# Causal attention on one core: four score banks and one masked maximum per row for the first pass, two banks for the second

**Trace summary.** The page is one execution under the profiler, slowest core; times in us unless marked ns, Lnnn a source line. Parts: engine busy times, 40 slices in busy tenths (PEclk is TensorE's granted clock), DMA queues, the critical chain, the costliest instruction groups (busy, mean ns, idle before and its releaser), DMA issues. The chain is left out here.

```text
span 2643.1 us, 42660 instructions
## 1 busy us (share of the span) xinstructions
PE 2345.7 (89%) x14763; PEld 1288.4 (49%) x14763; DVE 1825.4 (69%) x5268; ACT 1469.7 (56%) x3287; POOL 643.9 (24%) x563
## 2 busy tenths in 40 slices
PE   2789999999999999999983999999999969999992
PEld 0334445444454444445432566666666644554451
DVE  3777788787887878877812567676667844566674
ACT  1066666666766666666672466665664224555551
POOL 3100121211203112120212122222222143445413
PEclk9799999999999999999995999999999989999996
DMA  3734353444453453443304000000000012234313
GB/s 91 104 66 73 63 90 66 101 78 87 79 77 80 70 103 68 66 86 54 54 21 119 17 9 17 9 17 9 17 9 9 1 62 75 68 83 102 81 41 84
DMA packets 125718, 159.18 MB, mean 60 GB/s; under 512 B 22658, under 2 KB 83501, under 8 KB 125408
## 3 DMA queue, kind: packets, MB, share of 16 engines
q1 hardware_dynamic: 116288, 141.66, 26.7%
q0 software_dynamic: 9216, 14.78, 2.8%
HBM read 105.18 MB, written 61.74 MB: 63 GB/s over the span
## 5 line engine op out<-in xcount | busy, mean ns | idle before, releaser
L536 ACT ACTIVATE pf<-psT 128x512 f32<-128x512 f32 (+3 forms) x1536 | 671.8, 495 | 373.9 <-PE psT L844 267.9
L626 DVE CUSTOM_DVE_ANT_0 psS<-psS,mask_qk 128x128 f32<-128x128 f32 (+3 forms) x1024 | 495.1, 498 | 206.0 <-PE psS L832 204.7
L832 PE MATMUL psS<-ks,qs 96*128 96x512 bf16 (+3 forms) x1536 | 506.5, 335 | 53.6 <-DMA ks<-part_scratch 24.2
L841 PE MATMUL psT<-qs,ks 99*128 99x512 bf16 (+3 forms) x1536 | 491.5, 329 | 18.0 <-ACT pf L536 14.2
L629 DVE TENSOR_REDUCE m<-psS 128x1 f32<-128x512 f32 x512 | 350.0, 684 | 54.7 <-PE psS L832 53.3
L832 PEld LDWEIGHTS psS<-ks,qs 96*128 96x128 bf16 x1536 | 150.9, 98 | 283.1 <-issue 77.9
L815 PE MATMUL psO<-pf,vx 128*32 128x512 f32 (+3 forms) x3072 | 288.8, 494 | 0.0
L1439 POOL TENSOR_TENSOR l_pn<-l_pr,l_rs 128x1024 f32<-128x1024 f32 x64 | 121.3, 1896 | 549.2 <-DVE l_rs L1636 549.1
L844 PE MATMUL psT<-mask_kq,ident_b 128*128 128x128 bf16 x1024 | 223.6, 220 | 0.0
L841 PEld LDWEIGHTS psT<-qs,ks 99*128 99x128 bf16 x1536 | 150.4, 98 | 137.3 <-ACT pf L536 89.9
L1407 POOL DMA_INDIRECT chosen_scratch<-h_xb,rowT x128 | 127.8, 999 | 121.4 <-DVE h_xb L1797 77.5
(11 more groups left out here) (253 smaller groups left out, 4087.2 us busy)
## 6 DMA issues: line engine op xcount, KB each, us to landing
qs<-part_scratch SPq DMA_DIRECT2D x192, 128.0 KB, 6.8
ks<-part_scratch SPq DMA_DIRECT2D x192, 128.0 KB, 7.3
part_scratch<-qp SPq DMA_DIRECT2D x16, 768.0 KB, 3.6
part_scratch<-kp SPq DMA_DIRECT2D x16, 768.0 KB, 5.2
xin<-in_L_attn_x_dram SPq DMA_DIRECT2D x8, 1024.0 KB, 12.9
xres<-in_L_attn_x_dram SPq DMA_DIRECT2D x8, 1024.0 KB, 15.6
x_scratch<-xn SPq DMA_DIRECT2D x32, 256.0 KB, 2.1
l_xu<-x_scratch SPq DMA_DIRECT2D x16, 512.0 KB, 3.9
```

Source lines behind the costliest of these rows:

```text
L536: act.activation(pf[:, m % RING, h, 0:w], psT[:, n % 3, 0:w], ACT.Exp, scale=SCALE).then_inc(ex, 1)
L626: v.tensor_tensor_reduce(out=psS[:, n % 3, 0:w], in0=psS[:, n % 3, 0:w], in1=mask_qk[:, 512 - w:512], scale=1.0, scalar=-3e38, op0=ALU.add ...
L832: pe.matmul(psS[:, n % 3, 0:w], qs[g1][0:QK_ROWS, i, P * j:P * j + P], ks[g1][0:QK_ROWS, i, a:a + w], start=True, stop=True).then_inc(sc, 1)
L841: last = pe.matmul(psT[:, n % 3, 0:w], ks[hg][:, i, P * j:P * j + P], qs[hg][:, i, a:a + w], start=True, stop=not diag)
```

**Timings so far.**

| | before |
|---|---|
| median of 3 runs | 2644.81 us (2644.53 to 2646.18) |
| the profiled execution's own time | 2644.79 us |
| its span | 2643.1 us |
| TensorE busy over the span | 2345.7 us (89%) |
| VectorE busy | 1825.4 us (69%) |
| ScalarE busy | 1469.7 us (56%) |
| exponentials of the second pass (L536) | 1536, 671.8 us |
| masked maxima (L626) | 1024, 495.1 us, and 143.6 us for reading their accumulators |
| maxima without mask (L629) | 512, 350.0 us |

**Task.**

```python
    qkv = xn @ w_qkv.T + b_qkv
    qkv = qkv.reshape(b, s, 3, NH, HD).transpose(2, 0, 3, 1, 4)
    q, k, v = (qkv[0], qkv[1], qkv[2])
    scores = jnp.einsum('bhqd,bhkd->bhqk', q, k) * scale
    causal = jnp.tril(jnp.ones((s, s), dtype=bool))
    scores = jnp.where(causal[None, None], scores, -jnp.inf)
    probs = jax.nn.softmax(scores / TEMP, axis=-1)
    gate = jax.nn.sigmoid(xn @ w_ent.T + b_ent)
    gate = jnp.clip(gate, 0.1, 2.0)[:, None, None, :, 0]
    probs = probs * gate
    out = jnp.einsum('bhqk,bhkd->bhqd', probs, v)
    ...
    x = _layernorm(x + attn(x), axis=-1)
```

**Change tried.** The first pass gets four banks and the second pass two. A row of up to 512 columns takes the bank of its number; a longer row takes two neighbouring banks, 0 and 1 or 2 and 3 in turn. VectorE does one masked maximum for each row, over both banks for a long row, once the last chunk of the row is there; the maximum without mask (L629) is gone, and the mask is 1024 columns wide instead of 512. TensorE waits for first-pass banks at the first chunk of a row only, by a count of rows. The second pass waits for the exponential two items back.

```diff
-        mask_qk = sb("mask_qk", [P, 512], BF16)
+        mask_qk = sb("mask_qk", [P, S], BF16)
...
-        psS = pb("psS", [P, 3, 512])
-        psT = pb("psT", [P, 3, 512])
+        psS = pb("psS", [P, 4, 512])
+        psT = pb("psT", [P, 2, 512])
...
+        ROWS_S = HG * NT
...
+        def score_row(j):
+
+            first = j if j < 4 else 2 * (j % 2)
+            return psS[:].rearrange("p c n -> p (c n)")[:, 512 * first:512 * first + P * (j + 1)]
+
+        def row_before(i, j):
+
+            return NT * i + (-1, -1, 0, 0, 2, 4, 5, 6)[j]
...
-                        act.activation(pf[:, m % RING, h, 0:w], psT[:, n % 3, 0:w], ACT.Exp, scale=SCALE).then_inc(ex, 1)
+                        act.activation(pf[:, m % RING, h, 0:w], psT[:, n % 2, 0:w], ACT.Exp, scale=SCALE).then_inc(ex, 1)
...
-                        need(v, mx, BEATS * uu + BEATS // 2 * (half + 1))
+                        need(v, mx, ROWS_S * uu + ROWS_S // 2 * (half + 1))
...
-                        need(v, sc, BEATS * (u + 1) + n + 1)
                         if a + w == P * (j + 1):
-                            v.tensor_tensor_reduce(out=psS[:, n % 3, 0:w], in0=psS[:, n % 3, 0:w], in1=mask_qk[:, 512 - w:512], scale=1.0,
-                                                   scalar=-3e38, op0=ALU.add, op1=ALU.max, accum_out=m2[:, i, j, c:c + 1]).then_inc(mx, 1)
-                        else:
-                            v.tensor_reduce(m2[:, i, j, c:c + 1], psS[:, n % 3, 0:w], AX.X, ALU.max).then_inc(mx, 1)
+                            need(v, sc, BEATS * (u + 1) + n + 1)
+                            v.tensor_tensor_reduce(out=score_row(j), in0=score_row(j), in1=mask_qk[:, S - P * (j + 1):S], scale=1.0,
+                                                   scalar=-3e38, op0=ALU.add, op1=ALU.max, accum_out=m2[:, i, j, 0:1]).then_inc(mx, 1)
...
-                        need(pe, mx, BEATS * (u + 1) + n + 1 - 3)
-                        pe.matmul(psS[:, n % 3, 0:w], qs[g1][0:QK_ROWS, i, P * j:P * j + P],
+                        if a == 0:
+                            need(pe, mx, ROWS_S * (u + 1) + row_before(i, j))
+                        pe.matmul(score_row(j)[:, a:a + w], qs[g1][0:QK_ROWS, i, P * j:P * j + P],
                                   ks[g1][0:QK_ROWS, i, a:a + w], start=True, stop=True).then_inc(sc, 1)
...
-                        need(pe, ex, BEATS * u + n + 1 - 3)
-                        last = pe.matmul(psT[:, n % 3, 0:w], ks[hg][:, i, P * j:P * j + P], qs[hg][:, i, a:a + w],
+                        need(pe, ex, BEATS * u + n + 1 - 2)
+                        last = pe.matmul(psT[:, n % 2, 0:w], ks[hg][:, i, P * j:P * j + P], qs[hg][:, i, a:a + w],
                                          start=True, stop=not diag)
                         if diag:
-                            last = pe.matmul(psT[:, n % 3, 0:P], ident_b[:], mask_kq[:], start=False, stop=True)
+                            last = pe.matmul(psT[:, n % 2, 0:P], ident_b[:], mask_kq[:], start=False, stop=True)
```

More of the change, by code:

```diff
@@ L389, in _ @@
                                    pattern=[[-1, P]], channel_multiplier=1).then_inc(consts, 1)
-            pool.affine_select(out=mask_qk[:, 512 - P:512], in_=mask_qk[:, 512 - P:512], compare_op=ALU.is_ge, fill=NEG, base=0,
+            pool.affine_select(out=mask_qk[:, S - P:S], in_=mask_qk[:, S - P:S], compare_op=ALU.is_ge, fill=NEG, base=0,
                                pattern=[[-1, P]], channel_multiplier=1).then_inc(consts, 1)
```

**Effect.** Change in run time: +4.6%.

The changed kernel takes 2766.58 us (2764.14 to 2770.33), the kernel before 2645.49 us beside it: a ratio of 1.0459, with a 95% interval of 1.0441 to 1.0477. It is 121 us slower. The last exponential of the second pass ends at 1384.4 us in the trace before and at 1504.8 us in the trace after, so the loss lies in the causal stage.

The account below looks back on a forecast made before the run. The prediction took TensorE as nearest to full, busy 282 of 300 us and held up by late banks of either pass. It summed +48 us for exponentials and -25 us for maxima to +23 us: 2668 us, 8 times in 10 between 2618 and 2722.

Parts of the forecast that it names:

- both terms of the sum: Whole kernel: 48 us lost by the second pass's waits for exponentials, less 25 us gained from VectorE's maxima, giving +23 us.
- the loss of the second pass's bank: Second pass: a matmul waits for the exponential two beats back, not three; some 48 us over 1,200 us of full steps.
- the gain of the row maximum: VectorE's maxima in the first pass: half or less of 76 us saved lies on the path, taken as 25 us gain.
- the growth of TensorE's wait for exponentials: TensorE's weight loads in a steady 300 us: the wait for ScalarE's exponentials rises from 16 to 28 us.
- a round of over 1.1 us: Second pass: a 600 ns exponential and two matmuls ahead (about 0.45 us) make two beats need over 1.1 us, close to the beat.
- VectorE's saving: VectorE: 512 reductions of 684 ns go, masked maxima grow by about 536 ns; some 148 ns a long row, 76 us in all.
- that late start: Long rows: the maximum starts only with the second half, runs 0.8 to 1.2 us after it instead of 0.3 to 0.7.
- The route by which it would have been faster: Second pass: beats long enough to hide exponentials with two banks leave VectorE's 25 to 35 us gain, 2615 us; chance 0.32.

**Why the prediction was wrong.**

The prediction said slower, by 23 us, to 2668 us, in a range up to 2722 us; the time is 2766.6 us, 121 us more than before. The direction and the main cause were right, and both terms of the sum failed: the loss of the second pass's bank in size (48 us expected, 88 us measured), and the gain of the row maximum in sign (25 us of gain expected, some 31 us of loss measured).

**The main cause: the second pass's third bank.** With two banks instead of three for the second pass, and nothing else changed, the kernel took 2734.2 us: 88 us of the 121. The prediction had this mechanism (a matmul waits for the exponential two items back) but put it at 48 us. The step that failed is the growth of TensorE's wait for exponentials: it was expected to rise from 16 to 28 us in a steady stretch of 300 us, and rose to 54.0 us with this edit alone. All of the growth was counted as time, which would make 152 us of these 38 us in 300; 88 us were lost, as a part of the wait was hidden or only took the place of waits for maxima.

The prediction set a round of over 1.1 us against "the beat" as if all beats were alike, and took the 12 us of growth from no row. (Its two terms, 0.60 and 0.45 us, give 1.05 us; a round that was followed in the trace with two banks took 1.12 us.) In the mean two beats are long enough. In 11 steady units of the trace before, 1056 beats, a beat (one first-pass chunk and one second-pass item) takes 832 ns, so that two take 1.66 us, and a round (from the start of an item's matmul to the end of its exponential) takes 1.15 us. The mean hides that beats come in two kinds: in each group of eight, the step that holds the value products takes 1910 ns from one item to the next, and the seven others take 490 to 812 ns. In 356 of the 1056 beats, the item two beats later started before the exponential of this one had ended. With three banks it could; with two it has to wait. The step that lost most by the two banks went from 588 to 727 ns.

**The length of the exponential is only a part of it.** With the exponentials cut to at most 256 columns in both kernels, the distance of the changed kernel from the one before fell from 121 to 90.5 us. What is left of the exponential, the rest of the round (the matmul, its mask and the starts and signals between the engines) and other work of ScalarE ahead of an exponential remain, and so does the loss by the row maximum; how the 90.5 us divide among these wasn't measured.

**The row maximum: VectorE's saving came, its gain didn't.** VectorE's maxima were expected to cost 76 us less, and did: 495.1 + 350.0 us of busy time became 767.0 us, 78 us less (VectorE's busy time as a whole fell by only 25 us, from 1825.4 to 1800.3 us, as records overlap). The prediction took 25 us as gain; the row maximum costs some 31 us instead. With the rest of the change kept (pairs of banks, waits by rows), but the first 512 columns of each long row given their own maximum again, the kernel took 2735.0 us against 2766.6 us (1.0350 against 1.0459 times the kernel before). So the saved busy time was off the path, and a maximum that starts only with the second half of its row and holds both banks until its end was on it. The prediction named that late start, and netted it into a gain without pricing it for the one row that matters: the maximum of row 7, the longest of a head with 1024 columns, takes 1229 ns, and row 2 of the next head needs one of its banks three beats after row 7's last chunk is issued (rows 0 and 1 lie between). With row 7 alone split, the kernel took 2736.0 us, the loss by the row maximum given back within the intervals. The idle time ahead of row 2's weight load fell from 38.5 to 18.4 us over 128 heads, which is 20 of the 31 us; the place of the other 11 us stays open.

The Trainium skill, Perfetto Trace Analysis, section Optimizing Scalar/DVE Operations, says that larger grouped operations can raise throughput "if the engine is saturated". The runs agree that the condition counts: VectorE was busy 237 of 300 us in the kernel before, and with rows 4 to 6 merged beside a split row 7, 60 us less in its maxima changed nothing (2736.0 us, against 2735.0 us with all four split).

**The fourth bank of the first pass was worth nothing that shows.** With a fourth bank for the first pass added to the two banks of the second, each chunk keeping its own maximum, the kernel took 2731.5 us against 2734.2 us without it, inside the intervals. The Trainium skill, Perfetto Trace Analysis, section Matmul Optimizations, advises to use all 8 PSUM banks. Here seven and eight banks took the same time (with the two banks that both kernels keep for other results), and how the eight were divided decided: 2645.5 us with three banks for each pass, 2731.5 us with four for the first and two for the second.

**The route by which it would have been faster** needed the exponentials hidden with two banks; the kernel with two banks and nothing else changed shows, with its 2734.2 us, that they weren't.

**What to carry to other kernels.**

Price a bank taken from a ring by the round of one bank (matmul, signal, evacuation, signal) against the shortest run of beats of its producer, not against the mean beat: behind a long detour (here the value products, 1910 ns) come short beats, and the depth of the ring limits how far the producer gets ahead in them. Merging two evacuations into one saves busy time but holds both banks until the whole of it is done, and starts only when the last part is there; look up the next writer of those banks, for the longest case first. Time saved on an engine that idles a fifth of a stretch is no gain until a wait for it is seen to end last.

**What the runs showed that was not expected.**

The costs of merging were uneven: of four merged rows the longest alone carried the loss that shows (2736.0 us with it split, 2735.0 us with all four split, 2766.6 us with none). Gross waits are no price either: the weight loads' wait for exponentials grew by 180 us with the two banks alone, and the time by 88 us.

TensorE's clock isn't the main cause, but a small part of it isn't excluded. The granted clock over the causal stage was 1.00 before (140 to 1384 us), 0.99 with the second pass's bank alone taken away, and 0.98 after (143 to 1505 us). If TensorE had been held by its clock all through, 2% of these 1362 us would be some 27 us (an estimate from the granted clock) of the 121 us; no run tested it.
